# Four column tiles for the added row of banded scores in a two-layer transformer kernel on eight cores

## The chip, the cores and the metric

The kernel runs on all eight cores of one Trainium2 chip. Each core takes one of eight sequences (4096 tokens of 1024 features) through the same program; the cores exchange nothing. The metric is the device time in microseconds (us) of the slowest core. A change in it is called faster or slower from 2% on, since about that much can be told apart from no change.

## The reference

Two layers work on `x` of shape (8, 4096, 1024). Layer 0 is causal sigmoid attention of 16 heads and a gated feed-forward net of 3072 hidden features. Layer 1 is banded linear attention and a ternary projection. The change lies in the banded scores of layer 1:

```python
qkv = x @ W_qkv + b_qkv
q, k, v = jnp.split(qkv, 3, axis=-1)
scores = jnp.einsum('bid,bjd->bij', q, k) / scale        # scale = sqrt(1024 * 256) = 512
scores = scores * _band_mask(T, ATTN_SPAN, x.dtype)[None, :, :]
out = jnp.einsum('bij,bjd->bid', scores, v)
return _layer_norm(out, ln_w, ln_b)
```

`x` here is the normalised input n. With q = n Wq + bq and k = n Wk + bk, the score of a pair (i, j) is n_i (Wq Wk^T) n_j plus terms with a bias. One of these, `n_i (Wq bk) + bq bk`, depends on the query token alone: it is the same number for all keys of a query. This is the added row of this document.

## The kernel before

A core's 4096 tokens are cut into eight blocks of 512 (b = 0 to 7). The engines run one program each, all written from one list of items (`P.seq`), so that the order of work on every engine is fixed in advance; semaphores hold the engines together. In the list, the attention of block b+1 of layer 0 is laid over the dense work of blocks before it: between two visits of the attention stand pieces of the feed-forward net, of the banded scores and of the projection. TensorE gets its work in this order and never overtakes.

The items that matter here, for a block b:

- `g`, `u`, `y` are the feed-forward net (lines 901 and 927). `qk` are attention scores into the tile S (line 862, two heads as two row halves of 64), which ScalarE turns into `at` with a sigmoid (line 783). `av` sums values into the tile O (line 878). `ot` and `pt`, `t1`, `t2`, `t3` are transposes (lines 891 and 886).
- `q` 0 to 7 are the products n_i (Wq Wk^T), eight tiles of 128 features by 512 tokens (line 972); ScalarE moves them into `h` with a bias (line 824).
- `r` is the added row: `row`, line 978. It contracts the 1024 normalised features in eight steps (`dc`) of 128 with the column `wtk` (128 x 8, one column for a step) and sums them in PSUM row 0 of one bank of F (or of S, in the last block). ScalarE moves that row, scaled by 1/512 and with the constant `bb`, into row 0 of `srow` (line 832), whose other 127 rows are zero.
- `v` are the values (line 911), and `s` the banded scores: `band_scores`, line 985. For each tile of 128 keys eight matmuls with `h`, and then one more (line 991) with `ones`, a 128 x 128 matrix whose row 0 is one and whose others are zero, against `srow`: this adds the row's number to each key's score.
- `pc` (block 0, once) prepares `wtk`, `cq` and `bb` with DVE from line 1304 on.

The normalised features of the last six key tiles are kept in a ring, `kl`. The 512 tokens of a block lie in one piece in blocks 0, 2, 3, 5 and 6; in blocks 1 and 4 they wrap around the ring's end, and `turned` gives two pieces of 256 for each step, so that the row takes 16 matmuls of 256 tokens in the order of the steps, piece by piece. In block 7 the row is made in two halves of 256 tokens, eight matmuls each, as two separate items. There are thus nine row items in the program: five of 8 x 512, two of 16 x 256 and two of 8 x 256. In block 7 the banded scores of a half stand right behind its row; in the other blocks `v` (64 matmuls) comes between.

The matmul of the row has one column of weights. The profile shows its tile as `128*1`.

Of the kernel before, what the change touches and what calls it, by code (L numbers as in the profile page):

```python
# [6 lines left out]
F32 = mybir.dt.float32  # L7
BF16 = mybir.dt.bfloat16
# [426 lines left out]
class Prog:  # L435


    def __init__(self, nc, es):
# [25 lines left out]

        self.b2 = [sb(f"b2{n}", [128, 8, 2], BF16) for n in "qk"]
        self.cq = sb("cq", [128, 8], F32)
        self.wtk = sb("wtk", [128, 8], BF16)
        self.wtf = sb("wtf", [128, 8], F32)
        self.bb = sb("bb", [1, 2], F32)

# [304 lines left out]
def scalar_program(G, a):  # L775
    P = G.plan

    def attend(b, g):
        _, c, p = P.step[g]
        n = 512 - 128 * p if p < 4 else 512  # L780
        a.wait_ge(G.qk, g + 1)
        wait(a, G.av, g - ATS + 1)
        a.activation(out=G.at[g % ATS][:, :, 0:n], in_=G.S[g % 2][:, :, 0:n], func=AF.Sigmoid,  # L783
                     scale=0.5).then_inc(G.sa, 1)

    a.wait_ge(G.ld, 16 * G.ncols)
    for n in ("bvq", "bvk", "bvv"):
        a.activation(out=G.con[n][:], in_=G.con[n][:], func=AF.Sign).then_inc(G.sgn, 1)
    a.wait_ge(G.scl, 1)
    for item in P.seq:  # L790
        kind, b, i = item
        if kind == "qk":
            attend(b, i)
            continue
        if kind == "b3" and b == LAST:

            J = P.job["a3", b, i]
            a.wait_ge(G.lv, J + 1)
            a.activation(out=G.centred(4 * b + i)[0], in_=G.x[b % 3][:, i, :], func=AF.Identity,
                         bias=G.mv[J % JOBS][:, 0:1], scale=-1.0).then_inc(G.cn, 1)  # L800
            continue
        if kind not in ("pr", "g", "q", "r", "o") and (kind != "t3" or b < LAST):
            continue
        u = P.use[item]
        F, freed = G.F[u.bank], G.fr[u.bank]
        a.wait_ge(G.pf, u.number + 1)
        if kind == "pr":
            n, t0 = i // 2, i % 2 * 4
            a.activation(out=G.aout[:, t0:t0 + 4, n, :], in_=F[:].rearrange("p (t j) -> p t j", t=4),
                         func=AF.Copy).then_inc(freed, 1)  # L810
        elif kind == "g":
            if i > 1 or b:
                wait_freed(a, G, ("u", b if i > 1 else b - 1, (i - 2) % NH))
            a.activation(out=G.sg[i % 2][:], in_=F[:], func=AF.Sigmoid,  # L814
                         scale=1.0 / 127.0).then_inc(G.sd, 1)
        elif kind == "q":
            if b == 0 and i == 0:
                a.wait_ge(G.pcd, 5)
            o, lo, n = (i, 0, 512) if b < LAST else (i % 8, i // 8 * 256, 256)
            if b == LAST and i == 0:  # L820
                wait_filled(a, G, ("y", b, 11))
            if b == LAST and i == 8:
                wait_filled(a, G, ("y", b, 23))
            a.activation(out=G.h[:, o * 512 + lo:o * 512 + lo + n], in_=F[:, 0:n], func=AF.Identity,
                         bias=G.cq[:, o:o + 1], scale=1.0 / 512.0).then_inc(freed, 1)
        elif kind == "t3":
            a.activation(out=G.fm[:, :, i * 128:(i + 1) * 128],
                         in_=G.Fb[u.bank][:, 0:1024].rearrange("p (c k) -> p c k", c=8), func=AF.Copy
                         ).then_inc(freed, 1)
        elif kind == "r":  # L830
            lo, n = (0, 512) if b < LAST else (256 * i, 256)
            a.activation(out=G.srow[0:1, lo:lo + n], in_=F[0:1, 0:n], func=AF.Identity, bias=G.bb[:, 1:2],
                         scale=1.0 / 512.0).then_inc(freed, 1)
        elif kind == "o":
            n, z0 = 4 * b + i // 2, i % 2 * 512
            if b < LAST:
                wait(a, G.qb, 4 * b)
                if i == 6:
                    G.keys_stored(a, b + 2 if b < LAST - 1 else LAST)
            elif i == 0:  # L840
                a.wait_ge(G.ost, 64 * LAST)
            a.activation(out=G.centred(n)[0][:, z0:z0 + 512], in_=F[:], func=AF.Copy  # L842
                         ).then_inc(freed, 1)
# [4 lines left out]
def tensor_program(G, t):  # L848
# [84 lines left out]
    def turned(b, dc):  # L933

        k0 = 4 * b % 6 * 128
        if k0 <= 256:
            return ((G.kl[:, dc, k0:k0 + 512], 0, 512),)
        return ((G.kl[:, dc, 512:768], 0, 256), (G.kl[:, dc, 0:256], 256, 512))
# [37 lines left out]
            mm.then_inc(G.pf, 1)  # L976

    def row(b, half, u):
        for dc in range(8):
            for keys, lo, hi in turned(b, dc) if half is None else ((turned(b, dc)[half][0], 0, 256),):  # L980
                mm = t.matmul(G.F[u.bank][0:1, lo:hi], G.wtk[:, dc:dc + 1], keys, start=dc == 0 and lo == 0,
                              stop=dc == 7 and hi == (512 if half is None else 256))
        mm.then_inc(G.pf, 1)

    def band_scores(b, i, u):
# [14 lines left out]
                          stop=n == len(tiles) - 1)  # L1000
        mm.then_inc(G.pf, 1)

    t.wait_ge(G.msk, 9)
    begun = None
    for item in P.seq:
        kind, b, i = item
# [91 lines left out]
def vector_program(G, v):  # L1098
# [91 lines left out]
    v.memset(G.ones[:], 0.0).then_inc(G.msk, 1)  # L1190
    v.memset(G.srow[:], 0.0).then_inc(G.msk, 1)
    v.wait_ge(G.msk, 8)
    v.memset(G.ones[0:1, :], 1.0).then_inc(G.msk, 1)
    v.wait_ge(G.msk, 9)
    for item in P.seq:
        kind, b, i = item
        x = G.x[b % 3]
# [106 lines left out]
        elif kind == "pc":  # L1304
            one = lambda n: F[:, n:n + 16].rearrange("p (c k) -> p c k", k=2)
            v.tensor_copy(out=G.cq[:], in_=one(0)[:, :, 0]).then_inc(G.pcd, 1)
            v.tensor_copy(out=G.wtf[:], in_=one(16)[:, :, 0]).then_inc(G.pcd, 1)
            v.tensor_copy(out=G.bb[:], in_=F[0:1, 32:34]).then_inc(G.pcd, 1)
            v.wait_ge(G.pcd, 3)
            v.tensor_tensor(out=G.wtk[:], in0=G.wtf[:], in1=one(16)[:, :, 1], op=ALU.add  # L1310
                            ).then_inc(G.pcd, 1)
            v.scalar_tensor_tensor(out=G.bb[:, 1:2], in0=G.bb[:, 0:1], scalar=1.0, in1=G.bb[:, 1:2],
                                   op0=ALU.mult, op1=ALU.add).then_inc(G.pce, 1)
            v.tensor_tensor(out=G.cq[:], in0=G.cq[:], in1=one(0)[:, :, 1], op=ALU.add
                            ).then_inc(G.pce, 1)
            v.wait_ge(G.pce, 2)
            v.tensor_scalar(out=G.bb[:, 1:2], in0=G.bb[:, 1:2], scalar1=1.0 / 512.0, scalar2=None,
                            op0=ALU.mult).then_inc(freed, 1)
            v.tensor_scalar(out=G.cq[:], in0=G.cq[:], scalar1=1.0 / 512.0, scalar2=None,
                            op0=ALU.mult).then_inc(G.pcd, 1)  # L1320
        elif kind == "ot":
            part = x[:, :, i * 128:(i + 1) * 128]
            v.tensor_tensor(out=part, in0=part, in1=F[:].rearrange("p (i d) -> p i d", i=4),
                            op=ALU.add).then_inc(freed, 1)
        elif kind == "g":
            v.wait_ge(G.sd, NH * b + i + 1)
            v.scalar_tensor_tensor(out=G.sg[i % 2][:], in0=F[:], scalar=1.0 / 127.0 / 127.0,  # L1327
                                   in1=G.sg[i % 2][:], op0=ALU.mult, op1=ALU.mult).then_inc(freed, 1)
        elif kind == "u":
            wait_freed(v, G, ("g", b, i))  # L1330
            if b == 0 and i == 16:
                G.keys_stored(v, 1)
            v.tensor_tensor(out=G.h[:, i * 512:(i + 1) * 512], in0=G.sg[i % 2][:], in1=F[:],  # L1333
                            op=ALU.mult).then_inc(freed, 1)
        elif kind == "v":
            half = i // 4
            v.tensor_tensor(out=G.vl[:, (4 * b + i % 4) % 6, half * 512:half * 512 + 512], in0=F[:],  # L1337
                            in1=con["bv"][:, half * 512:half * 512 + 512], op=ALU.add
                            ).then_inc(freed, 1)
        elif kind == "s":  # L1340
            j, q0, width = (BANDS if b < LAST else HALVES)[i]
            beyond = q0 - 128 * max(j - 2, 0)
            m0 = 128 * max(2 - j, 0) + beyond
            v.tensor_tensor(out=G.masked(b, SO[j] + beyond, width), in0=F[:, 0:width],
                            in1=G.band[:, m0:m0 + width], op=ALU.mult).then_inc(freed, 1)
        elif kind == "z":
            n, half = 4 * b + i % 4, i // 4
            part = x[:, i % 4, half * 512:half * 512 + 512]
            v.wait_ge(G.pb, n + 1)
            v.scalar_tensor_tensor(out=part, in0=F[:], scalar=G.inv[n % 4][:], in1=part,  # L1350
                                   op0=ALU.mult, op1=ALU.add).then_inc(freed, 1)
# [59 lines left out]
```

## Time and profile before

| what | us |
| --- | --- |
| median of three runs | 2461.2 |
| lowest and highest of the three | 2456.43, 2717.04 |
| profiled execution, its own time | 2454.86 |
| its span, first to last instruction of the slowest core | 2453.2 |
| spans of the eight cores | 2437.0 to 2453.2 |
| TensorE busy in the span | 2245.9 (92%) |
| VectorE (DVE), ScalarE (ACT), GpSimd (POOL) busy | 1225.5, 1240.3, 313.6 |

In the views, PE is TensorE's matmuls and PEld its weight loads, which overlap them. A matmul's own duration there includes its run through the array (270 ns for 256 tokens), while the next starts much earlier; what a run of matmuls costs is therefore read from the start of its first to the start of what follows. The chain of waits is the chain of work that ended last, followed back from the last instruction; only what lies on it can shorten the execution when it becomes shorter.

### The profile page before, as it was taken

To read this page: it belongs to the slowest core of one execution; us is meant where nothing else is said; L and a number is where in the kernel's file an instruction comes from. 1 tells how busy PE (TensorE), PEld (TensorE's weight loads), DVE (VectorE), ACT (ScalarE), POOL (GpSimd) and SP (SyncE) were. 2 spreads that over 40 slices of the span, in tenths; PEclk is the share of its full clock that TensorE was granted. 3 is DMA by queue.
4 is the path that set the end of the run, shared out by engine and by line. 5 is a ranking of instruction groups with operands and counts; after the bars stand their busy time and mean duration, and the time that the engine had idled before them with its cause. 6 is when DMAs were issued, how large, how long until landed. Compare 5 with 4: busy or idle time off the path is not lost.

```text
span 2453.2 us, 44823 instructions; the slowest of 8 cores (2437.0 to 2453.2 us)
## 1 busy us (share of the span) xinstructions
PE 2245.9 (92%) x13202; PEld 943.0 (38%) x13202; DVE 1225.5 (50%) x2302; ACT 1240.3 (51%) x1517; POOL 313.6 (13%) x327
## 2 busy tenths in 40 slices
PE   4779889998999999998999999999999999999976
PEld 2433343334443333333333344333333333344443
DVE  5444547533673537535475253652434631348355
ACT  3223235333554356555666656767668777641012
POOL 3110112101110201102010020110110100201022
PEclk9899989999999999999999999999999999999998
DMA  9999877784567743476335763346733356423664
GB/s 182 193 173 189 263 164 164 173 286 160 136 168 206 269 130 116 154 242 201 98 122 164 228 202 104 121 133 208 242 121 112 117 176 187 154 70 128 223 223 163
DMA packets 143633, 421.32 MB, mean 172 GB/s; under 512 B 15600, under 2 KB 27888, under 8 KB 143088
## 3 DMA queue, kind: packets, MB, share of 16 engines
q1 hardware_dynamic: 130272, 364.98, 46.4%
q0 software_dynamic: 13136, 53.48, 13.3%
q8 instruction: 124, 2.03, 0.3%
q14 instruction: 101, 0.83, 0.1%
HBM read 410.01 MB, written 58.72 MB: 191 GB/s over the span
## 4 chain that ended last, share of the span: by engine, by line
PE 75%; DVE 10%; DMA 7%; issue 6%; ACT 2%; POOL 0%; DVEq 0%; SPq 0%; ACTq 0%; POOLq 0%
PE F L901 20%; PE F L927 11%; PE S L862 10%; PE O L878 9%; PE F L911 8%; PE F L972 5%; DMA w<-wgu 3%; PE F L886 2%; PE S L901 2%; DMA wb<-w 2%; ACT at L783 1%; PE F L989 1%; DMA w<-wb 1%; PE F L998 1%; PE F L891 1%
## 5 line engine op out<-in xcount | busy, mean ns | idle before, releaser
L783 ACT ACTIVATE at<-S 128x1024 bf16<-128x1024 f32 (+3 forms) x1152 | 1034.3, 952 | 776.6 <-PE S L862 775.1
L901 PE MATMUL F<-fq,w 128*128 128x512 bf16 x2784 | 662.0, 382 | 24.3 <-DMA w<-wgu 18.0
L901 PEld LDWEIGHTS F<-fq,w 128*128 128x128 bf16 x2784 | 252.8, 98 | 385.0 <-issue 121.0
L927 PE MATMUL F<-w,h 128*128 128x512 bf16 x1440 | 342.0, 380 | 12.0 <-DMA w<-wb 9.0
L862 PE MATMUL S<-qh,kv 64*128 64x512 bf16 (+1 forms) x2240 | 332.4, 370 | 15.8 <-ACT at L783 10.1
L719 POOL TENSOR_TENSOR rs<-ve,half 128x1 f32<-128x1 f32 x160 | 105.3, 659 | 1643.8 <-DVE ve L1110 1636.2
L878 PE MATMUL O<-at,kv 128*64 128x512 bf16 (+1 forms) x2240 | 284.9, 374 | 10.4 <-DVE at L1237 8.2
L1327 DVE SCALAR_TENSOR_TENSOR sg<-F,sg 128x512 f32<-128x512 f32 x175 | 120.8, 690 | 274.9 <-ACT sg L814 273.9
L927 PEld LDWEIGHTS F<-w,h 128*128 128x128 bf16 x1440 | 129.4, 98 | 196.0 <-issue 62.6
L814 ACT ACTIVATE sg<-F 128x512 f32<-128x512 f32 x175 | 105.1, 601 | 159.9 <-PE F L901 152.3
L878 PEld LDWEIGHTS O<-at,kv 128*64 128x64 bf16 x2240 | 105.4, 110 | 179.7 <-issue 123.6
L862 PEld LDWEIGHTS S<-qh,kv 64*128 64x128 bf16 x2240 | 77.6, 94 | 246.2 <-issue 238.0
L1333 DVE TENSOR_TENSOR h<-sg,F 128x512 bf16<-128x512 f32 x173 | 118.6, 686 | 93.3 <-PE F L901 89.8
L1237 DVE TENSOR_TENSOR at<-at,tri 128x256 bf16<-128x256 bf16 x256 | 71.5, 291 | 129.6 <-ACT at L783 124.3
L972 PE MATMUL F<-kl,w 128*128 128x512 bf16 (+1 forms) x632 | 122.8, 347 | 14.3 <-DVE kl L1302 14.3
L911 PE MATMUL F<-w,fm 128*128 128x512 bf16 x472 | 117.7, 385 | 6.5 <-DVE fm L1302 3.2
L1337 DVE TENSOR_TENSOR vl<-F,c_bv 128x512 bf16<-128x512 f32 x59 | 40.7, 691 | 159.9 <-PE F L911 159.5
L1281 DVE SCALAR_TENSOR_TENSOR x<-F,x 128x512 f32<-128x512 f32 x60 | 41.2, 690 | 145.2 <-PE F L927 145.2
L911 PE MATMUL F<-w,kl 128*128 128x512 bf16 x472 | 112.9, 386 | 0.8 <-DMA w<-wb 0.8
L1105 DVE BATCH_NORM_STATS2 st<-x 128x6 f32<-128x512 f32 x132 | 90.8, 688 | 16.3 <-ACT x L842 11.7
L744 POOL TENSOR_TENSOR x<-x,c_bias 128x1024 f32<-128x1024 f32 x32 | 76.2, 2382 | 127.1 <-DVE h L1128 84.8
L1106 DVE BATCH_NORM_STATS2 st<-x 128x6 f32<-128x512 f32 x132 | 89.1, 675 | 0.0
(175 smaller groups left out, 1800.6 us busy)
## 6 DMA issues: line engine op xcount, KB each, us to landing
w<-wb SPq DMA_DIRECT2D x400, 512.0 KB, 4.5
kv<-kvd SPq DMA_DIRECT2D x280, 256.0 KB, 3.6
w<-wgu POOLq DMA_DIRECT2D x60, 512.0 KB, 9.5
w<-ad SPq DMA_DIRECT2D x36, 512.0 KB, 4.5
XOUT<-x SPq DMA_DIRECT2D x32, 512.0 KB, 5.3
x<-XIN SPq DMA_DIRECT2D x28, 512.0 KB, 7.3
wb<-w SPq DMA_DIRECT2D x28, 512.0 KB, 7.0
wb<-wd POOLq DMA_DIRECT2D x12, 512.0 KB, 42.6
```

The lines of the kernel that those rows point to most:

```text
L719: e.tensor_tensor(out=G.rs[J % JOBS][:], in0=G.ve[J % JOBS][:], in1=G.half[:], op=ALU.pow).then_inc(G.lp, 1)
L783: a.activation(out=G.at[g % ATS][:, :, 0:n], in_=G.S[g % 2][:, :, 0:n], func=AF.Sigmoid, scale=0.5).then_inc(G.sa, 1)
L814: a.activation(out=G.sg[i % 2][:], in_=F[:], func=AF.Sigmoid, scale=1.0 / 127.0).then_inc(G.sd, 1)
L862: mm = t.matmul(G.S[g % 2][:, h, 0:512 - q0], keys[r, p % 4 * 128:p % 4 * 128 + 128], Q[r, q0:512], start=True, stop=True)
L878: mm = t.matmul(G.O[64 * h:64 * h + 64, q0:512], values[:, 64 * h:64 * h + 64], G.at[g % ATS][:, h, 0:512 - q0], start=p == 0, stop=p == 4 ...
L901: mm = t.matmul(G.F[u.bank][:], weights(load)[:, w0 + dc * 128:w0 + dc * 128 + 128], G.fq[:, dc, :], start=dc == 0, stop=dc == 7)
L911: mm = t.matmul(G.F[u.bank][:], tile(dc), weights(loads[dc // 4])[:, dc % 4 * 512:dc % 4 * 512 + 512], start=dc == 0, stop=dc == 7)
L927: mm = t.matmul(G.F[u.bank][:], G.h[:, h0:h0 + 128], weights(load)[:, j * 512:j * 512 + 512], start=n % 6 == 0 and j == 0, stop=n % 6 == 5 ...
L972: mm = t.matmul(G.F[u.bank][:, lo:hi], weights(load)[:, w0 + dc * 128:w0 + dc * 128 + 128], keys, start=dc == 0 and lo == 0, stop=dc == 7 ...
L1105: v.bn_stats(out=st[:, 0:6], in_=row[:, 0:512])
L1327: v.scalar_tensor_tensor(out=G.sg[i % 2][:], in0=F[:], scalar=1.0 / 127.0 / 127.0, in1=G.sg[i % 2][:], op0=ALU.mult, op1=ALU.mult).then_in ...
L1333: v.tensor_tensor(out=G.h[:, i * 512:(i + 1) * 512], in0=G.sg[i % 2][:], in1=F[:], op=ALU.mult).then_inc(freed, 1)
```

## The change

`wtk` becomes 128 x 8 x 32: each step's column is followed by 31 columns of zeros, written once at the start. Step `dc` then runs as a matmul of 32 columns in the column tile `dc % 4` of the array and writes PSUM partitions 32*(dc%4) to 32*(dc%4)+31. Steps 0 to 3 start the four tiles, steps 4 to 7 add to them and end them. PSUM then holds four partial rows, on partitions 0, 32, 64 and 96, with zeros between. ScalarE moves all 128 partitions into `srow`, with a bias column `bcol` that is zero but for partition 0. `ones` has ones in rows 0, 32, 64 and 96, so that the matmul on line 991, whose shape stays, adds the four parts. TensorE's first wait on the masks counts to 14 instead of 9.

```diff
-        self.wtk = sb("wtk", [128, 8], BF16)
+        self.wtk = sb("wtk", [128, 8, 32], BF16)
+        self.bcol = sb("bcol", [128, 1], F32)
...
-            a.activation(out=G.srow[0:1, lo:lo + n], in_=F[0:1, 0:n], func=AF.Identity, bias=G.bb[:, 1:2],
+            a.activation(out=G.srow[:, lo:lo + n], in_=F[:, 0:n], func=AF.Identity, bias=G.bcol[:],
                          scale=1.0 / 512.0).then_inc(freed, 1)
...
     def row(b, half, u):
         for dc in range(8):
+            p = 32 * (dc % 4)
             for keys, lo, hi in turned(b, dc) if half is None else ((turned(b, dc)[half][0], 0, 256),):
-                mm = t.matmul(G.F[u.bank][0:1, lo:hi], G.wtk[:, dc:dc + 1], keys, start=dc == 0 and lo == 0,
-                              stop=dc == 7 and hi == (512 if half is None else 256))
+                mm = t.matmul(G.F[u.bank][p:p + 32, lo:hi], G.wtk[:, dc, :], keys,
+                              start=dc < 4 and lo == 0, stop=dc > 3 and hi == (512 if half is None else 256),
+                              tile_position=(0, p))
         mm.then_inc(G.pf, 1)
...
-    t.wait_ge(G.msk, 9)
+    t.wait_ge(G.msk, 14)
...
-    v.memset(G.ones[0:1, :], 1.0).then_inc(G.msk, 1)
-    v.wait_ge(G.msk, 9)
+    for row in (0, 32, 64, 96):
+        v.memset(G.ones[row:row + 1, :], 1.0).then_inc(G.msk, 1)
+    v.memset(G.wtk[:], 0.0).then_inc(G.msk, 1)
+    v.memset(G.bcol[:], 0.0).then_inc(G.msk, 1)
+    v.wait_ge(G.msk, 14)
...
-            v.tensor_tensor(out=G.wtk[:], in0=G.wtf[:], in1=one(16)[:, :, 1], op=ALU.add
+            v.tensor_tensor(out=G.wtk[:, :, 0], in0=G.wtf[:], in1=one(16)[:, :, 1], op=ALU.add
                             ).then_inc(G.pcd, 1)
...
-            v.tensor_scalar(out=G.bb[:, 1:2], in0=G.bb[:, 1:2], scalar1=1.0 / 512.0, scalar2=None,
+            v.tensor_scalar(out=G.bcol[0:1, :], in0=G.bb[:, 1:2], scalar1=1.0 / 512.0, scalar2=None,
                             op0=ALU.mult).then_inc(freed, 1)
```

No instruction changes its place. On TensorE, around the row of block 5, the program before has these rows (the tile written, the tiles read, columns of weights by tokens, how many):

```order
L862 MATMUL S<-qh,kv 128x512 x4
L981 MATMUL F<-kl,wtk 1x512 x8
L878 MATMUL O<-at,kv 64x512 x8
L862 MATMUL S<-qh,kv 128x512 x4
L911 MATMUL F<-w,kl 128x512 x12
```

and the changed program has these at the same place:

```order
L864 MATMUL S<-qh,kv 128x512 x4
L985 MATMUL F<-kl,wtk 32x512 x8
L880 MATMUL O<-at,kv 64x512 x8
L864 MATMUL S<-qh,kv 128x512 x4
L913 MATMUL F<-w,kl 128x512 x12
```

The eight matmuls stay where they are, with 32 columns instead of one; the line numbers move by the lines added above them. On DVE, at the very start, the changed program has

```order
L1196 MEMSET srow 128x512
L1199 MEMSET ones 1x128 [waits msk]
L1199 MEMSET ones 1x128 x3
L1200 MEMSET wtk 128x256
L1201 MEMSET bcol 128x1
L1110 BN_STATS st<-x 128x6 [waits msk,xl0]
```

where the program before goes from one memset of `ones` straight to the statistics of the first tokens: five small memsets are added ahead of them. SP and POOL have the same rows as before.

## Rows read from the trace of the kernel before

**Rows 1.** The page: span, and the chain that ended last by engine.
```profile
span 2453.2 us, 44823 instructions; the slowest of 8 cores (2437.0 to 2453.2 us)
...
PE 75%; DVE 10%; DMA 7%; issue 6%; ACT 2%; POOL 0%; DVEq 0%; SPq 0%; ACTq 0%; POOLq 0%
```

**Rows 2.** The chain in order of time (start, duration in us, what), around three rows.
```profile
331.83 1.82 PE F L981 x8
...
601.64 1.84 PE F L981 x16
...
2349.34 0.98 PE S L981 x8
...
2350.40 0.47 ACT srow L832
```

**Rows 3.** Timeline of TensorE, last block (start, us, engine, line, operation, [idle before <-releaser]).
```profile
2347.43 1.04 PE L972 MATMUL F<-kl,w 128*128 128x256 bf16 x8
2348.30 1.04 PE L972 MATMUL S<-kl,w 128*128 128x256 bf16 x8
2349.27 1.03 PE L981 MATMUL S<-kl,wtk 128*1 128x256 bf16 x8
2351.12 0.61 PE L989 MATMUL F<-h,kl 128*128 128x128 bf16 x8 [0.81 <-ACT srow L832]
```

**Rows 4.** Timeline of TensorE and ScalarE around the row of block 5.
```profile
1808.60 1.89 PE L981 MATMUL F<-kl,wtk 128*1 128x512 bf16 x8
1808.82 1.93 ACT L783 ACTIVATE at<-S 128x1024 bf16<-128x1024 f32 x2
...
1810.42 1.05 PE L878 MATMUL O<-at,kv 128*64 128x512 bf16 x8
...
1811.40 0.61 PE L862 MATMUL S<-qh,kv 64*128 64x512 bf16 x4
```

**Rows 5.** Timeline of TensorE: sixteen matmuls of one column and two tokens.
```profile
107.10 0.54 PE L964 MATMUL F<-b2k,b2q 128*1 128x2 bf16 x16
107.57 1.03 PE L886 MATMUL F<-idb,kl 128*128 128x128 bf16 x8
```

**Rows 6.** Timeline of TensorE: value sums with pairs of 512, 384, 256, 128 tokens.
```profile
1791.14 0.73 PE L878 MATMUL O<-at,kv 128*64 128x512 bf16 x8
1791.81 0.66 PE L891 MATMUL F<-idf,of 128*128 128x128 f32 x4
```

**Rows 7.** Timeline of TensorE and ScalarE around the row of block 6.
```profile
2158.67 1.89 PE L981 MATMUL F<-kl,wtk 128*1 128x512 bf16 x8
...
2159.46 0.69 ACT L824 ACTIVATE h<-F,cq 128x512 bf16<-128x512 f32 x1
...
2160.65 0.68 ACT L832 ACTIVATE srow<-F,bb 1x512 bf16<-1x512 f32 x1 [0.50 <-PE F L981]
...
2161.24 1.90 ACT L783 ACTIVATE at<-S 128x1024 bf16<-128x1024 f32 x2
...
2162.98 0.70 PE L862 MATMUL S<-qh,kv 64*128 64x512 bf16 x4
```

**Rows 8.** Timeline of DVE at the start.
```profile
2.84 0.48 DVE L1191 MEMSET srow<- 128x512 bf16 x1
3.47 0.17 DVE L1193 MEMSET ones<- 1x128 bf16 x1
5.75 0.69 DVE L1105 BATCH_NORM_STATS2 st<-x 128x6 f32<-128x512 f32 x1 [2.11 <-DMA x<-XIN]
```

**Rows 9.** Groups of ScalarE by line and form (last: count, busy us, mean ns, idle before).
```profile
L824 ACT ACTIVATE h<-F,cq 128x512 bf16<-128x512 f32 x56 | 38.7, 691 | 16.3 <-PE F L972 15.5
...
L832 ACT ACTIVATE srow<-F,bb 1x512 bf16<-1x512 f32 x7 | 4.7, 673 | 1.7 <-PE F L981 1.6
```

**Rows 10.** The chain in order of time, in block 1's feed-forward net.
```profile
454.22 1.74 PE F L901 x8
456.00 0.66 issue
456.66 6.74 DMA w<-wgu
```

## The prediction

> **What bounds the kernel now.** I read the page first, for the chain that ended last: three quarters of the span lie on TensorE, a tenth on VectorE, 7% on transfers [rows 1]. Work taken from TensorE counts, then, where it lies on this chain. So I went through the chain in order of time around each of the nine row items (line 981), and all nine lie on it, whole: the first with 1.82 us from its own start to that of the next work, those with two pieces (blocks 1 and 4) with 1.84, each half of block 7 with 0.98 [rows 2]. Five of 1.82, two of 1.84 and two of 0.98 make 14.7 us, 0.6% of the span. That is the most that the change could take away if the row cost nothing at all; so a gain of 2% can't come of it, and the question is how much of 14.7 us goes.
>
> What a row consists of is read from the timeline of TensorE, from start to start. In block 7, eight matmuls of 256 tokens over the whole array take 0.87 us to the next eight, and 0.97 to the row's first [rows 3]: 0.109 for each and an edge of 0.10 where the work passes to the narrow row. At 512 tokens, 1.82 less that edge is 1.72, or 0.215 for each of eight. A matmul of one column holds the array as long as one of 128 columns.
>
> **The change part by part.** *Do tiles run side by side?* The value sums on line 878 use two column tiles of 64, each with its own stream of 128 rows of tokens. Eight matmuls of 512 tokens there take 0.98 us from start to start [rows 4]; in turn they would take 8 x 0.215 = 1.72. So two streams do run side by side; four are not in this trace. I take four, as the nearest form, and keep two and none for the rivals.
>
> *How fast do they follow each other?* The weights of each tile have to be loaded first. From below: sixteen matmuls of one column and two tokens take 0.47 us with the edge behind them, 0.37 without, which is 23 ns for a load and its matmul [rows 5]. From above: eight value sums, most of them short, take 0.67 with the edge, 0.57 without, 71 ns each with loads of 64 columns [rows 6]. Loads of 32 columns lie between; being nearer to one column, I take about 25 ns.
>
> *The five whole rows.* Steps 0 to 3 start 25 ns apart, steps 4 to 7 follow in their tiles: 2 x 0.215 + 3 x 0.025 + 0.10 = 0.61 instead of 1.82, so 1.2 saved. At 71 ns it would be 8 x 0.071 + 0.10 = 0.67 and 1.15 saved; with no stagger 0.53 and 1.29.
>
> *The two rows in pieces.* Here both pieces of a step go to one tile, one after the other, and only then comes the next tile. As matmuls start in the order of the program throughout the timeline, the second piece of a step waits for its first, and holds the next step's first piece behind it: only one neighbour overlaps. Sixteen matmuls take nine times 0.109 instead of sixteen: 0.98 + 0.10 = 1.08 instead of 1.84, 0.76 saved. If they could pass each other it would be 1.84 - (4 x 0.109 + 0.10) = 1.30; at 71 ns each 1.84 - 1.24 = 0.60. I take 0.76. TensorE: Matmul & The Clock Gate (section Part 3, The mechanism) in the Trainium skill says that matmuls start and end strictly in program order, which is the case I chose; no run here tests it with tiles of this form.
>
> *The two halves of block 7.* What counts is the last start, since ScalarE and then the scores wait for the row's end [rows 3]: 7 x 0.109 = 0.76 becomes 0.109 + 3 x 0.025 = 0.18, 0.58 saved; at 71 ns 0.50 and 0.26 saved; with no stagger 0.65.
>
> *Edges.* The row with one column already has its edge in the trace, 0.97 against 0.87 [rows 3], so it already runs in another mode than its neighbours, and I add nothing. TensorEngine Tiling (Array Packing), section Key Properties, in the Trainium skill says that a change of tiling mode drains the engine; had the old row run in the full mode, that rule would charge two edges more for each of nine rows, 1.8 us by the edge measured above, and the sum below would fall from 8.7 to 6.9. The trace speaks for the first reading.
>
> *What costs nothing.* The five memsets stand ahead of the first statistics on DVE, behind a memset that ends at 3.64, and DVE then waits 2.11 us for tokens until 5.75 [rows 8]. Four of them at the 0.17 of a small one, and at most 0.48 (128 x 512) for the 128 x 256 of `wtk`, are 1.16: hidden by that wait; uncovered they would cost 1.2 us once. ScalarE's move of the row works on 128 partitions instead of one; a move of that size takes 691 ns on line 824, this one 673 [rows 9], 0.02 more. The matmul with `ones` keeps its shape, and the small operations of `pc` their number.
>
> *The sum.* 5 x 1.2 + 2 x 0.76 + 2 x 0.58 = 8.7 us. With the slow bounds 5 x 1.15 + 2 x 0.60 + 2 x 0.26 = 7.5, with the quick ones 5 x 1.29 + 2 x 1.30 + 2 x 0.65 = 10.4.
>
> *What is late next.* In the late blocks ScalarE's sigmoids come nearest. In block 5 the scores that now start at 1811.40 would start at 1810.2; the second of the pair, 0.27 later, needs the tile S of the sigmoid that ends at 1808.82 + 1.93 = 1810.75 [rows 4]: 0.3 to 0.35 of the gain is waited away. In block 6 ScalarE is busy with line 824 until 2160.15 (2159.46 + 0.69), then moves the row (0.68, now from 2160.65), so that its next sigmoids start only 0.45 earlier than 2161.24; the scores at 2162.98 need them, and keep some 0.45 of 1.2 [rows 7]. Together 1.1 us go back. In blocks 0 to 4 I found the tile S free in time. That leaves 8.7 - 1.1 = 7.6 us.
>
> Against the profiled execution (2454.86; its span is 1.7 shorter) this gives 2447.3. The median of the runs shown is 2461.2 and the lowest 2456.43; the level of these two and the profiled one is 2457.5, and I predict from there: 2457.5 - 7.6 = 2450.
>
> **The rivals.** *Two streams at most.* The trace shows no more than two [rows 4]. A whole row then takes 4 x 0.215 + 0.02 + 0.10 = 0.98 and saves 0.84, the rows in pieces 0.76 as before (they overlap in pairs anyway), a half 7 x 0.109 - (3 x 0.109 + 0.02) = 0.41: 4.2 + 1.5 + 0.8 = 6.5, less 0.5 for ScalarE: 2451.5. Chance 0.08.
>
> *The change doesn't do what it says.* If tiles of 32 columns go in turn, nothing is saved and nothing is lost: 2457.5. The value sums speak against it, but at 64 columns. Chance 0.09.
>
> *Slower.* If each change of column tile within a row cost what a change of mode costs, and the streams did not overlap, seven edges of 0.10 would come to each of nine rows: 6.3 us, 2464. It decides as soon as such a step costs anything and the streams go in turn; the value sums, which change tiles at each matmul and pay one edge for eight, speak against it. Even then it is 0.3%. Chance 0.04.
>
> *Hidden behind transfers.* In blocks 0 to 2 the chain passes through transfers of weights, such as the 6.74 us of a load at 456.66 [rows 10]. There the load begins right behind work of TensorE, so it moves forward with it. If it is instead the memory that sets the pace, the gains of blocks 0 and 1 (1.2 + 0.76) are waited away: 2457.5 - 5.6 = 2452. Chance 0.12.
>
> **How the numbers follow.** The forecast itself has 0.67: 2445 to 2455, which are the bounds 7.5 and 10.4 less what ScalarE takes back, and a level uncertain by some 3 us (2454.86 to 2461.2). Two streams and transfers fall into the same stretch; to take in that nothing happens, the range reaches to 2461, and down to 2443 for the quick bounds. The slower case stays outside. All cases are within 2% (49 us), about the least that a measurement of this kernel tells from no change: same 0.98, and 0.01 each way for what I haven't seen.
>
> **What would show it.** In the timeline of the changed kernel a whole row should go from start to start in about 0.6 us (0.98 with two streams, 1.82 in turn, 2.5 with edges), a row in pieces in 1.1 and, if matmuls can pass each other, 0.54. The halves of block 7 should end 0.6 earlier, with the wait for `srow` behind them as long as before (0.81). In block 6 the scores behind the row should show a new wait for ScalarE of some 0.7. The first statistics on DVE should still start at 5.75. I am wrong if a row keeps its 1.8, or if the rows shrink and the chain does not.

## The result, and the profile after

| what | before, us | changed, us |
| --- | --- | --- |
| median of all runs at the first measurement | 2458.46 | 2447.02 |
| profiled execution | 2454.86 | 2446.07 |
| its span, slowest core | 2453.2 | 2444.2 |
| mean span of the eight cores in that execution | 2446.2 | 2437.0 |

The ratio of the two is 0.9954, with a 95% interval from 0.9940 to 0.9968: 11 us less, between 8 and 15. The forecast was 7.6 us less and 2450 in a range of 2443 to 2461, within 2%. (Some executions of either kernel, from 2568 to 2717 us, ran at a lower granted clock on one half of the chip and are left out of the ratios and of the means below.) The mean span of the eight cores is the sharper measure: over the sixteen executions of the kernel before that were measured beside the last runs below, its standard deviation (how far single executions typically lie from their mean) is 2.0 us, against 3.8 for the time. Between the two profiled executions it fell by 9.2 us, which is thus uncertain by several us. Over all executions that the changed kernel had beside those sixteen (six, the last run below) it is 2437.4 against 2448.0: 10.6 us less, with a 95% interval from 9.1 to 12.1. (The four executions of the first measurement lie lower still, at 2435.2.)

The page of the changed kernel shows the same picture as [rows 1]:

```profile
span 2444.2 us, 44828 instructions; the slowest of 8 cores (2427.2 to 2444.2 us)
...
PE 74%; DVE 9%; DMA 8%; issue 6%; ACT 2%; POOL 1%; SPq 0%; DVEq 0%; ACTq 0%; POOLq 0%
```

Seven of the nine rows still lie on the chain in order of time, as in [rows 2], now short. The two others, in block 5 and in the first half of block 7, have become so short that the chain passes through ScalarE beside them (the lines of L785 and L826):

```profile
336.58 0.55 PE F L985 x8
...
603.22 0.56 PE F L985 x16
...
1804.41 1.04 ACT at L785
...
2340.74 0.30 ACT h L826
...
2394.08 0.36 PE S L985 x8
...
2394.82 0.48 ACT srow L834
```

The timeline of TensorE gives the row from its start to the next start. A whole row (block 5) first, then a row in pieces (block 1), then the two halves of block 7, which answer to [rows 3] and [rows 4]:

```profile
1803.29 0.61 PE L985 MATMUL F<-kl,wtk 128*32 128x512 bf16 x8
...
1803.84 1.05 PE L880 MATMUL O<-at,kv 128*64 128x512 bf16 x8
```

```profile
603.14 0.63 PE L985 MATMUL F<-kl,wtk 128*32 128x256 bf16 x16
603.71 0.60 PE L864 MATMUL S<-qh,kv 64*128 64x512 bf16 x4
```

```profile
2340.57 0.40 PE L985 MATMUL S<-kl,wtk 128*32 128x256 bf16 x8
2341.82 0.61 PE L994 MATMUL F<-h,kl 128*128 128x128 bf16 x8 [0.85 <-ACT srow L834]
...
2393.04 1.04 PE L974 MATMUL F<-kl,w 128*128 128x256 bf16 x8
2394.01 0.40 PE L985 MATMUL S<-kl,wtk 128*32 128x256 bf16 x8
2395.54 0.61 PE L994 MATMUL F<-h,kl 128*128 128x128 bf16 x8 [1.13 <-ACT srow L834]
```

A whole row takes 0.55 instead of 1.82, one in pieces 0.57 instead of 1.84, and from a half's start to the scores behind it 1.25 and 1.53 instead of 1.85 both times. The seven of blocks 0 to 6 save 1.27 each, the halves 0.60 and 0.32: 9.8 us in all.

What comes back shows in the same timeline, now with ScalarE: in block 5, in block 6 and, a little, in block 4 the attention scores behind a row wait for a sigmoid.

```profile
1803.51 1.93 ACT L785 ACTIVATE at<-S 128x1024 bf16<-128x1024 f32 x2
...
1805.58 0.39 PE L864 MATMUL S<-qh,kv 64*128 64x512 bf16 x2 [0.37 <-ACT at L785]
```

```profile
2155.90 0.90 PE L864 MATMUL S<-qh,kv 64*128 64x512 bf16 x4
...
2156.14 0.69 ACT L826 ACTIVATE h<-F,cq 128x512 bf16<-128x512 f32 x1
...
2156.71 0.70 ACT L834 ACTIVATE srow<-F,bcol 128x512 bf16<-128x512 f32 x1
...
2159.38 0.39 PE L864 MATMUL S<-qh,kv 64*128 64x512 bf16 x2 [0.31 <-ACT at L785]
```

```profile
1480.10 0.39 PE L864 MATMUL S<-qh,kv 64*128 64x512 bf16 x2 [0.17 <-ACT at L785]
```

The four scores at 2155.90 take 0.90 where such four take 0.61 [rows 4], so 0.29 of waiting hides in them. With 0.31, 0.37 and 0.17 this is 1.1 us. The rows thus account for 9.8 - 1.1 = 8.7 us. That it comes so close to the 9.2 of the profiled pair is in part luck: from the row of block 6 to the first half of block 7 the cores of this pair save 3.5 us on average, where the rows and ScalarE's waits make 0.7, and from the row of block 2 to that of block 6 only 2.5 where they make 4.5. Against the 10.6 over more executions some 2 us are not found in the rows; the interval begins at 9.1.

### The profile page after: what moved, and what is told of

It is laid out like the page before. It is cut to its first block, busy times and chain, and to the rows that moved or that the text cites. A ratio compares the mean times of both kernels' runs of the same rounds, so it can differ in the third digit from the quotient of the medians.

```text
span 2444.2 us, 44828 instructions; the slowest of 8 cores (2427.2 to 2444.2 us)
## 1 busy us (share of the span) xinstructions
PE 2238.1 (92%) x13202; PEld 936.5 (38%) x13202; DVE 1225.1 (50%) x2307; ACT 1239.1 (51%) x1517; POOL 313.0 (13%) x327
## 4 chain that ended last, share of the span: by engine, by line
PE 74%; DVE 9%; DMA 8%; issue 6%; ACT 2%; POOL 1%; SPq 0%; DVEq 0%; ACTq 0%; POOLq 0%
PE F L903 20%; PE F L929 11%; PE S L864 10%; PE O L880 9%; PE F L913 8%; PE F L974 5%; DMA w<-wgu 3%; DMA w<-wb 2%; PE F L888 2%; PE S L903 2%; DMA wb<-w 2%; ACT at L785 2%; PE F L994 2%; PE F L893 1%; DVE st L1110 1%
## 5 line engine op out<-in xcount | busy, mean ns | idle before, releaser
L785 ACT ACTIVATE at<-S 128x1024 bf16<-128x1024 f32 (+3 forms) x1152 | 1034.1, 951 | 777.0 <-PE S L864 775.5
L974 PE MATMUL F<-kl,w 128*128 128x512 bf16 (+1 forms) x632 | 120.5, 342 | 13.9 <-DVE kl L1310 13.8
L1110 DVE BATCH_NORM_STATS2 st<-x 128x6 f32<-128x512 f32 x132 | 90.8, 688 | 14.3 <-ACT x L844 11.2
```

The source lines that it names most:

```text
L974: mm = t.matmul(G.F[u.bank][:, lo:hi], weights(load)[:, w0 + dc * 128:w0 + dc * 128 + 128], keys, start=dc == 0 and lo == 0, stop=dc == 7 ...
L1110: v.bn_stats(out=st[:, 0:6], in_=row[:, 0:512])
```

## The experiments

**All steps in one column tile.** Does the gain come from the four tiles, or from something else that was edited?

```diff
-            p = 32 * (dc % 4)
+            p = 0
...
-                              start=dc < 4 and lo == 0, stop=dc > 3 and hi == (512 if half is None else 256),
+                              start=dc == 0 and lo == 0, stop=dc == 7 and hi == (512 if half is None else 256),
...
-            a.activation(out=G.srow[:, lo:lo + n], in_=F[:, 0:n], func=AF.Identity, bias=G.bcol[:],
+            a.activation(out=G.srow[0:32, lo:lo + n], in_=F[0:32, 0:n], func=AF.Identity, bias=G.bcol[0:32, :],
```

(And `ones` has its one in row 0 alone.)

> All eight steps of a row in one column tile of 32, one after the other; the wider weights, the memsets and the bias column of the change stay, ScalarE moves 32 partitions. If the gain is the four tiles running side by side, a whole row takes 1.82 us from start to start again, a row in pieces 1.84, and the time is that of the kernel before, ratio 1.000 (0.998 to 1.002). If a part of the 11 us comes from the other edits or from shifts that they cause, the rows take 1.82 and the ratio is 0.998 or less.

Measured: ratio 0.9996 (0.9981 to 1.0010), mean span 2448.1. The row of block 3 in its timeline takes 1.83 us again:

```profile
1173.44 1.90 PE L985 MATMUL F<-kl,wtk 128*32 128x512 bf16 x8
1175.27 1.04 PE L913 MATMUL F<-w,kl 128*128 128x512 bf16 x4
```

With one tile the rows are as long as before, and the ratio shows no gain: what the rows gain comes from the tiles running side by side. That the columns of zeros, the memsets and the bias column gain nothing at all isn't shown as sharply. Over all executions of this run (eight, against ten of the kernel before) the mean span is 1.7 us less, with an interval from 0.2 more to 3.7 less. So a part of the 2 us that the rows don't hold may belong to these other edits; it stays open. Against this run the six executions of the changed kernel are 9.4 us less (7.8 to 11.0), which holds the 8.7 of the rows, though they were measured in another session, in which the kernel before had a mean span of 2448.0 instead of 2448.5.

**The old row made twice.** Is the row's time worth its full price at each place?

```diff
-        for dc in range(8):
+        for dc in [*range(8)] * 2:
```

> The kernel before with each row made twice into the same bank (the second pass starts the sum anew, so the result stays). If the row's time lies on the chain in all nine places, 5 x 1.72 + 2 x 1.74 + 2 x 0.87 = 13.8 us more, ratio 1.0056. If later waits take up a good part of what changes there, as they might with the gain, less than half: under 7 us, ratio below 1.003.

Measured: ratio 1.0089 (1.0060 to 1.0118), mean span 2461.2, which is 15.0 us more. The rows grew as foreseen, here in block 3 to 3.55 us:

```profile
1181.29 3.61 PE L981 MATMUL F<-kl,wtk 128*1 128x512 bf16 x16
1184.84 1.04 PE L911 MATMUL F<-w,kl 128*128 128x512 bf16 x4
```

As a whole nothing swallowed the time. The spans agree with the 13.8 us of the rows: over the three executions from 2469 to 2479 us their mean is 14.3 us above that of ten executions of the kernel before (10.8 to 17.9). The ratio of the times gives more (15 to 29 us), and why it does is not settled. In block 7 alone the price was not full: its two halves grew by 1.8 us, and from the first half's row to the end the eight cores took only 0.4 us more on average (105.6 against 105.2, uncertain by some 0.5).

**Two tiles instead of four.**

```diff
-            p = 32 * (dc % 4)
+            p = 32 * (dc % 2)
```

(With start and stop for two steps each, and `ones` and the move of the row cut to two parts.)

> The steps alternate between two column tiles of 32 instead of four. Side by side: a whole row 4 x 0.215 + 0.10 = 0.96 us, halfway in streams; a row in pieces 8 x 0.109 + 0.10 = 0.97 if matmuls of different tiles can pass each other, 9 x 0.109 + 0.10 = 1.08 if they start in program order; 6.5 to 7 us under the kernel before. If a narrow tile gains nothing from a neighbour, 1.82.

Measured: 2449.01 us in the one execution, mean span 2438.7, 7.5 less than in the profiled execution before. A whole row (block 2) and one in pieces (block 1) in its timeline:

```profile
884.81 1.04 PE L985 MATMUL F<-kl,wtk 128*32 128x512 bf16 x8
885.78 0.39 PE L913 MATMUL F<-w,kl 128*128 128x512 bf16 x1
```

```profile
606.21 1.05 PE L985 MATMUL F<-kl,wtk 128*32 128x256 bf16 x16
607.20 0.60 PE L864 MATMUL S<-qh,kv 64*128 64x512 bf16 x4
```

0.97 and 0.99: two streams save two thirds of what four do, and the row in pieces shows 0.99, which is nearer to the 0.97 of matmuls that pass each other than to the 1.08 of those that don't.

**Neighbours in one tile.** The rows in pieces came out at 0.57 where I had 1.08. Either matmuls of another tile overtake one that waits for its tile, or something about pieces was misread. The order of tiles tells it apart:

```diff
-            p = 32 * (dc % 4)
+            p = 32 * (dc // 2)
...
-                              start=dc < 4 and lo == 0, stop=dc > 3 and hi == (512 if half is None else 256),
+                              start=dc % 2 == 0 and lo == 0, stop=dc % 2 == 1 and hi == (512 if half is None else 256),
```

> Steps 0 and 1 in the first tile, 2 and 3 in the second, and so on: neighbours in program order now share a tile. If matmuls of other tiles can pass one that waits for its tile, as the 0.56 us of the rows in pieces suggest, a whole row stays at 0.55 and a row in pieces at 0.56. If matmuls start strictly in program order, a whole row takes 5 x 0.215 + 0.10 = 1.18 and a row in pieces 13 x 0.109 + 0.10 = 1.52.

Measured: 2449.51 us, mean span 2436.1. A whole row (block 2) and one in pieces (block 1):

```profile
882.58 0.62 PE L985 MATMUL F<-kl,wtk 128*32 128x512 bf16 x8
883.13 2.12 PE L913 MATMUL F<-w,kl 128*128 128x512 bf16 x9
```

```profile
603.31 0.65 PE L985 MATMUL F<-kl,wtk 128*32 128x256 bf16 x16
603.89 0.60 PE L864 MATMUL S<-qh,kv 64*128 64x512 bf16 x4
```

0.55 and 0.58, nowhere near 1.18 and 1.52. The second matmul of a tile waits for its tile, and those of other tiles behind it in the program go ahead. A view that counts the matmuls of line 985 in a stretch shows it directly (stretch, its length, TensorE's matmuls busy and their number, the same for weight loads, granted clock as a share of 2.4 GHz, DMA share and GB/s). Here are the first 0.03 us of the whole row above:

```profile
882.58:882.61 0.03, 0.03 (x4) 0.03 (x7) 1.00 0.00 0
```

Four matmuls run in it. By program order the second of them would be step 1, in the same tile as step 0, and it could not have begun before 0.215. The changed kernel itself shows the same in its row in pieces:

```profile
603.10:603.20 0.10, 0.06 (x4) 0.06 (x8) 1.00 0.00 0
```

Four matmuls run within the first 0.06 us, where the second in the program is the second piece of step 0, which could not have begun before 0.109. The text on the kernel before says that TensorE never overtakes; among matmuls in different column tiles it does.

**The row over all 128 columns.** Was the edge of the narrow row already paid?

```diff
-                mm = t.matmul(G.F[u.bank][p:p + 32, lo:hi], G.wtk[:, dc, :], keys,
+                mm = t.matmul(G.F[u.bank][:, lo:hi], G.wtk[:, 16 * dc:16 * dc + 128], keys,
...
-                              start=dc < 4 and lo == 0, stop=dc > 3 and hi == (512 if half is None else 256),
-                              tile_position=(0, p))
+                              start=dc == 0 and lo == 0, stop=dc == 7 and hi == (512 if half is None else 256))
```

(`wtk` is 128 x 256 with a step's column every 16, so up to seven of the other 127 columns are not zeros but those of later steps; `ones` has its one in row 0 alone and leaves their sums out.)

> The row's weights fill all 128 columns (127 of them zeros), one step after the other in the whole array. If the old row of one column already ran in a mode of its own and paid an edge of 0.10 us on both sides, these edges go: from the last q product of block 7 to the row 0.87 us instead of 0.97, and 1.72 to 1.73 instead of 1.82 from the row of block 0 to the values behind it. If the old row ran in the mode of the whole array, its edges have another cause and stay: 0.97 and 1.82.

Measured, in its timeline, from the last product of block 7 to the row, and from the row of block 0 to the values behind it:

```profile
2346.84 1.04 PE L974 MATMUL S<-kl,w 128*128 128x256 bf16 x8
2347.71 1.04 PE L984 MATMUL S<-kl,wtk 128*128 128x256 bf16 x8
```

```profile
333.66 1.90 PE L984 MATMUL F<-kl,wtk 128*128 128x512 bf16 x8
335.40 2.75 PE L913 MATMUL F<-w,kl 128*128 128x512 bf16 x12
```

0.87 and 1.74: the edges go where the neighbour works over the whole array. Where scores or value sums stand behind the row (blocks 1, 5 and 6) it keeps its 1.82 to 1.84: an edge stays ahead of that work. So the row with one column did not run in the mode of the whole array, and the change added no edge: in the changed kernel it is 0.97 from the last product to the second half's row (2393.04 to 2394.01), as before. The one profiled execution of this run took 2453.42 us, mean span 2443.5.

**The values first.** In the changed kernel the last block waits 0.85 and 1.13 us for the moved row. An order with the values ahead of the scores should cover that:

```diff
-... half(0) + s(0, 1, 2) + v(0) + sums(0)
+... half(0) + v(0) + s(0, 1, 2) + sums(0)
...
-            + s(4, 5, 6) + v(2) + sums(2) ...
+            + v(2) + s(4, 5, 6) + sums(2) ...
```

> The changed kernel with one more change: in block 7 the 16 matmuls of the values that follow (v) stand between each half's row and its banded scores. The waits of the scores for the moved row (0.85 and 1.13 us in the changed kernel's trace) should be gone, since 3.4 us of v cover ScalarE's move. The value sums behind then wait for the last masked scores instead of for the last values (1.16 and 1.19 us now), which is about 0.9. In all 2.0 to 2.6 us less from the first half's row to the end, ratio to the changed kernel 0.999. If VectorE sets the end of this stage, the wait moves behind the scores and nothing is gained.

> The changed kernel itself once more, beside the one with the values first. By the rows of its trace (5 x 1.27 + 2 x 1.28 + 0.59 + 0.31 = 9.8 us saved at their places, less what ScalarE takes back) it should stand 8 to 10 us under the kernel before, ratio 0.9959 to 0.9967. The first measurement, 0.9954 (0.9940 to 0.9968), leaves room for up to 15 us, which would need a gain that the rows don't hold.

Measured side by side: 0.9959 (0.9945 to 0.9974) for the values first, 0.9959 (0.9945 to 0.9974) for the changed kernel again; mean spans 2434.9 and 2437.8 in the profiled executions, 2437.9 and 2437.4 over all (ten and six). No difference in time can be told. In the timeline the waits for the row are gone, and the values wait for their weights instead:

```profile
2349.18 1.02 PE L913 MATMUL S<-w,kl 128*128 128x512 bf16 x4 [0.86 <-DMA w<-wb]
...
2350.50 1.02 PE L913 MATMUL S<-w,kl 128*128 128x512 bf16 x4 [0.29 <-DMA w<-wb]
...
2402.65 1.02 PE L913 MATMUL S<-w,kl 128*128 128x512 bf16 x4 [1.61 <-DMA w<-wb]
2403.91 1.02 PE L913 MATMUL S<-w,kl 128*128 128x512 bf16 x4 [0.24 <-DMA w<-wb]
```

The row's wait had covered a part of the arrival of these weights; neither of my two theories had that. A part only: from the first half's row to the end the eight cores take 102.6 us on average, against 104.2 and 104.5 in the two profiles of the changed kernel (each uncertain by some 0.3 to 0.4). This stretch is thus 1.6 to 1.9 us shorter, just under the 2.0 to 2.6 expected, and too little to be told in the time of the whole. Whether the order gains more with an earlier load was not tried.

## Why the prediction was right, and where a term was off

- *The rows are on the chain at full price*: right for the rows before the change. The old row made twice cost its time (less in block 7), and the new one gave its time back. Once short, two of the nine are no longer on the chain, which passes through ScalarE there.
- *Four streams run side by side*: right; one tile gives nothing, two give 0.97, four 0.55 for a whole row.
- *25 ns from tile to tile*: too much. 0.55 less the edge of 0.10 is 0.45, against 0.43 for two matmuls in turn: some 20 ns in all instead of 75. In block 5 four of the eight start within 0.02 us (1803.29 to 1803.31). A load of 32 columns hides almost wholly here. Worth 0.06 x 5 = 0.3 us.
- *The rows in pieces, 0.76 saved each*: the term that failed. I took the order of starts in the program for an order that always holds, and so chose the lower case; it is 1.27 each, the upper case, 1.0 us in all. The page TensorE: Matmul & The Clock Gate (section Part 3, The mechanism) of the Trainium skill, which I had put behind that choice, says that matmuls start strictly in program order; these runs disagree for matmuls in different column tiles (0.55 instead of 1.18 us with neighbours in one tile), and the measurement decides.
- *The halves of block 7, 0.58 each*: 0.60 and 0.32. I had let the end of the row alone decide when ScalarE moves it. In the second half ScalarE began its move of the last product (line 826) only as the row ended, so that the move of the row began late; the wait for it is 1.13 instead of the 0.81 that I had expected to stay. The kernel before has the same late move, 0.39 us behind the end of the product, covered there by the longer row; why it is late is not shown. Here are ScalarE's two moves before, then after:

```profile
2402.88 0.48 ACT L824 ACTIVATE h<-F,cq 128x256 bf16<-128x256 f32 x1 [0.69 <-PE F L972]
2403.55 0.47 ACT L832 ACTIVATE srow<-S,bb 1x256 bf16<-1x256 f32 x1 [0.20 <-PE S L981]
```

```profile
2394.45 0.47 ACT L826 ACTIVATE h<-F,cq 128x256 bf16<-128x256 f32 x1 [0.68 <-PE S L985]
2394.82 0.47 ACT L834 ACTIVATE srow<-S,bcol 128x256 bf16<-128x256 f32 x1
```

- *No new edges*: right, shown by the row over all columns.
- *ScalarE takes back 1.1 us*: right in sum. Block 5 waits 0.37 (0.30 to 0.35 forecast), block 6 0.60 (some 0.7; half of it falls on the scores right behind the row, where I had put it all on the later ones), and block 4, which I had found free, 0.17.
- *The memsets are hidden*: right. On DVE of the changed kernel they end before 4.8, and the first statistics still wait for tokens, 1.40 us now. They start at 6.18 instead of the 5.75 that I had named as a sign, since in this execution the tokens landed later:

```profile
4.73 0.06 DVE L1201 MEMSET bcol<- 128x1 f32 x1
6.18 0.69 DVE L1110 BATCH_NORM_STATS2 st<-x 128x6 f32<-128x512 f32 x1 [1.40 <-DMA x<-XIN]
```

- *Hidden behind transfers*: not seen. Had the gains of blocks 0 and 1 been waited away, 2.5 of the 8.7 us would be missing; the mean span fell by 10.6 (9.1 to 12.1). But single cores differ by some us in the blocks with transfers, so that a loss of under 1 us there could not be told.

Step by step, 8.7 + 0.3 + 1.0 - 0.2 = 9.8 us at the rows, and 8.7 instead of 7.6 after ScalarE: 1.1 us more, inside the range. The two measurements of the time, 0.9954 and 0.9959, are 11 and 10 us, both with intervals that hold 8.7. The mean span, the sharper measure, has 10.6 with an interval that lies just above it; what the 2 us beyond the rows are is open.

## What to carry to other kernels

Before pricing a change, find how much of the chain the touched work is: here 14.7 us of 2453 bounded the gain at 0.6% before anything else was asked. A matmul with one column of weights cost as much here as one with 128 (0.109 us for 256 tokens), and when its contraction is long, its steps can go side by side into column tiles and be added by a matmul that is there anyway; what it gives is read from start to start, and what comes back is read from the engine that the freed one feeds. An order that takes a wait away can uncover a transfer that the wait had covered: the waits just behind it, those for weights too, are to be looked at first. And before a sum of single rows is held against one difference of two executions, see how far executions of one kernel lie apart: here a match within 0.5 us was closer than that measure allows.

## What the runs showed of the hardware that was not expected

Matmuls in different column tiles overtake each other: one that waits for its own tile does not hold up those behind it that have another (0.55 us for a whole row and 0.58 for one in pieces with neighbours in one tile, where program order would give 1.18 and 1.52). Four streams of 128 rows by 512 tokens run side by side with almost no loss: 0.45 us without the edge instead of 1.72. And a matmul with one column of weights, with no tile asked for, does not run in the mode of the whole array: it has an edge of 0.10 us behind such work (0.97 instead of 0.87) and of 0.08 ahead of it (1.82 instead of 1.74), and with 128 columns of mostly zeros these edges go.
